# A residual stream kept without its mean, with column 129 for the mean and sums of squares on ScalarE

## The edit

The stream from block A's second sub-layer on is kept with its mean subtracted, in tiles 130 wide: column 0 holds the constant sqrt(128 * eps), columns 1 to 128 the centred features, column 129 the mean's share. To keep it centred, the weights and biases that write into the stream are centred over their output side on ScalarE (`centre`: a copy with an accumulated sum, then a bias of that sum), which also gives them a 129th column. Four norms of each lane then take their variance as a sum of squares of columns 0 to 128 with ScalarE's `Square` and its accumulator (`square`); two stay on bn_stats. Block B's weights are no longer centred on the input side. `x1` is centred by a GpSimd addition (`x1c`). `h` no longer subtracts a mean. The root in the group norm is 8 instructions instead of 10. The orders (`TURNS_TAKEN`) and the warm-up matmuls (`WARM_STEPS`, 21 before, 28 after) are set anew.

```diff
-WARM_STEPS = {("turn", A, 0): 3, ("gturn", A, 0): 4, ("x2turn", A, 0): 1, ("ffn2", A, 0): 1,
-              ("turn", A, 1): 2, ("gturn", A, 1): 4, ("x2turn", A, 1): 3, ("ffn2", A, 1): 1,
-              ("hturn", B, 0): 2}
+WARM_STEPS = {("turn", A, 0): 5, ("qk", A, 0): 2, ("wo", A, 0): 2, ("ffn2", A, 0): 5, ("turn", A, 1): 1,
+              ("carry", A, 1): 1, ("gturn", A, 1): 5, ("x2turn", A, 1): 2, ("gturn", B, 0): 2,
+              ("hturn", B, 0): 1, ("wo", B, 1): 1, ("score", B, 1): 1}
...
-    "vector": ("x1 var_ret q k gate mask0 mask1 heads roots t2 norm0 norm1 x2 var_f2 x3 var_mod h srep "
-               "rank weigh x4",
-               "var_ret q k gate um mask0 mask1 heads t2 norm0 norm1 x2 var_mod h srep rank weigh x4"),
-    "scalar": ("xt_ret v tanh qt kt um y gt xt_f2 xt_mod act0 act1 tanh_w act2 act3 base",
-               "xt_ret v qt kt tanh sq gt xt_mod base act0 act1 tanh_w act2 act3"),
-    "gpsimd": ("xb root_f1 root_ret um_sum gw gb late x2b root_f2 root_mod scales",
-               "root_ret um_sum roots0 roots1 root_mod scales"),
+    "vector": ("x1 var_ret q k gate mask0 mask1 heads roots t2 norm0 norm1 x2 x3 h srep rank weigh x4",
+               "q k gate um mask0 mask1 heads t2 norm0 norm1 x2 h srep rank weigh x4"),
+    "scalar": ("xt_ret v tanh qt kt um centre1 y centre2 gt xt_f2 ss_mod xt_mod act0 act1 tanh_w act2 act3 base",
+               "xt_ret ss_ret v qt kt tanh sq gt ss_mod xt_mod base act0 act1 tanh_w act2 act3"),
+    "gpsimd": ("xb root_f1 root_ret x1c um_sum gw gb late x2b root_f2 root_mod scales",
+               "root_ret late um_sum roots0 roots1 root_mod scales"),
...
-    "scalar": "010000011111010011000000101010110100110111101000010001111111",
+    "scalar": "0100010010111100010101010101000101100100010111011110000100010011111111",
...
                     else:
                         attend_b(b, half)
-
-                    if blk == A and b == 0 and half:
-                        pe.wait_ge(s["late_in"], 16)
-                        nc.tensor.matmul(bank(b, 3), cen, w_qkv1, start=True, stop=True)
-                        nc.tensor.matmul(bank(b, 2, 0, VF), cen, w_g1, start=True, stop=True).then_inc(s["cen_1"], 1)
...
+            def centre(dst, w, signal, scale=1.0, down=-1.0 / P, parts=P):
+
+                nc.scalar.activation(spent[0:parts, :], w, ACT.Copy, scale=down, accum_out=dst[:, P:W]) \
+                    .then_inc(s["act_step"], 1)
+                steps[0] += 1
+                act.wait_ge(s["act_step"], steps[0])
+                nc.scalar.activation(dst[:, 0:P], w, ACT.Identity, bias=dst[:, P:W], scale=scale).then_inc(s[signal], 1)
+
+
+            def square(b, src, j, dst, signal, done, n):
+                wait(act, done, b, n)
+                ins = nc.scalar.activation(sq[b][:, j * W:(j + 1) * W], src[b][:, j, 0:W], ACT.Square, accum_out=dst[b][:, j:j + 1])
+                if j == NT - 1:
+                    ins.then_inc(s[signal, b], 1)
...
-                    if b == 0:
-                        act.wait_ge(s["cen_1"], 1)
-                        nc.scalar.activation(w_g1, bank(b, 2, 0, VF), ACT.Copy, scale=0.5).then_inc(s["w_g1"], 1)
-                    if b == 0:
-                        nc.scalar.copy(w_qkv1, bank(b, 3)).then_inc(s["w_qkv1"], 1)
...
+                elif step == "centre1" and b == 0:
+                    act.wait_ge(s["w_ffn"], 1)
+                    centre(w_ffn2[:], w_ffn[:], "cent_ffn", ROOT_P, -ROOT_P / P)
+                    act.wait_ge(s["w_bias"], 1)
+                    centre(bias_c[:], bias_b, "cent_ffn")
+                elif step == "centre1":
+                    act.wait_ge(s["side_in"], 16)
+                    centre(w_o0c[:], w_o0, "cent_o0")
+                elif step == "centre2" and b == 0:
+                    act.wait_ge(s["mid_in"], 32)
+                    centre(browc[:], brow[:], "cent_mod", parts=1)
+                    for f in range(NF):
+                        centre(w2_c[:, f, :], w2_s[:, f, :], "cent_mod")
+                elif step == "centre2":
+                    act.wait_ge(s["late_in"], 16)
+                    nc.scalar.activation(w_g1, w_g1, ACT.Copy, scale=0.5 * ROOT_P).then_inc(s["w_g1"], 1)
+                    act.wait_ge(s["w_rest"], 2)
+                    for k in range(2):
+                        centre(w_o1c[:, k, :], w_o1[:, k, :], "cent_o1", gsize[:, 0:1], gsize[:, 1:2])
                 elif step == "xt_f2":
-                    keep_halves(b, xt[b], (1, 3), "turned", 2 * TURNS["f2", A] - 2, "xt")
+                    for j in range(NT):
+                        square(b, x2, j, ve, "ve", "x2", j + 1)
+                        if j % 2:
+                            half = j // 2
+                            wait(act, "turned", b, 2 * TURNS["f2", A] - 1 + half)
+                            nc.scalar.copy(xt[b][:, half * 2:half * 2 + 2, :], bank(b, (1, 3)[half], 0, 2 * P)
+                                           .rearrange("p (j n) -> p j n", j=2)).then_inc(s["xt", b], 1)
+                elif step == "ss_ret":
+                    for j in range(NT):
+                        square(b, x4, j, ve_ret, "ve_ret", "x", NT + j + 1)
+                elif step == "ss_mod":
+                    for j in range(NT):
+                        if blk == A:
+                            square(b, x3, j, ve, "ve", "x3", j + 1)
+                        else:
+                            square(b, x2, j, ve, "ve", "x2", NT + j + 1)
...
+                elif step == "x1c":
+                    wait(pool, "mean", b, 1)
+                    wait(pool, "x", b, NT)
+                    nc.gpsimd.tensor_tensor(x1c[b][:, :, 0:P], x1[b][:], x1c[b][:, :, P:W].to_broadcast((P, NT, P)), ALU.add) \
+                        .then_inc(s["x1c", b], 1)
...
-                    for turn in range(3):
-                        ordered(nc.vector.tensor_tensor(r2, r, r, ALU.mult))
-                        ordered(nc.vector.scalar_tensor_tensor(r2, r2, -0.5, v, ALU.mult, ALU.mult))
-                        ins = nc.vector.scalar_tensor_tensor(r, r2, 1.5, r, ALU.add, ALU.mult)
-                        if turn < 2:
-                            ordered(ins)
-                    ins.then_inc(s["grstd", b], 1)
+                    ordered(nc.vector.tensor_tensor(r2, r, r, ALU.mult))
+                    ordered(nc.vector.tensor_tensor(r2, r2, v, ALU.mult))
+                    ordered(nc.vector.scalar_tensor_tensor(r2, r2, -10.0 / 3.0, r2, ALU.add, ALU.mult))
+                    ordered(nc.vector.scalar_tensor_tensor(r, r2, 5.0, r, ALU.add, ALU.mult))
+                    ordered(nc.vector.tensor_tensor(r2, r, r, ALU.mult))
+                    ordered(nc.vector.scalar_tensor_tensor(r2, r2, -0.5 * ROOT_SIZE ** 2, v, ALU.mult, ALU.mult))
+                    nc.vector.scalar_tensor_tensor(r, r2, 1.5, r, ALU.add, ALU.mult).then_inc(s["grstd", b], 1)
...
                 elif step == "h":
+                    src = x3[b] if blk == A else x2[b]
                     wait(dve, "rstd", b, NORMS["mod", blk])
-                    nc.vector.scalar_tensor_tensor(nmr[b][:], mv[b][:, 0, :], -0.5, rstd[b][:], ALU.mult, ALU.mult) \
-                        .then_inc(s["nmr", b], 1)
-                    wait(dve, "nmr", b, n)
-                    for j in range(NT):
-                        nc.vector.tensor_scalar(h[b][:, j, :], src[:, j, :], rstd[b][:, j:j + 1], nmr[b][:, j:j + 1], ALU.mult,
-                                                ALU.add).then_inc(s["h", b], 1)
+                    for j in range(NT):
+                        nc.vector.tensor_scalar(h[b][:, j, :], src[:, j, 1:W], rstd[b][:, j:j + 1], ROOT_P, ALU.mult,
+                                                ALU.mult).then_inc(s["h", b], 1)
```

More of the change, by code:

```diff
@@ L29 @@
 ROOT_BITS = 0x5F3759DF
+ROOT_SIZE = 0.375
 BANK = 512
@@ L34 @@
 NH = S // HC
+W = P + 1
+ROOT_P = P ** 0.5
 A, B = 0, 1
@@ L51 @@
                "score up0 up1 row down0 up2 up3 down1 down2 down3 count rest"),
[1 row of a table removed]
-               "rank weigh x4",
[4 rows of a table removed]
-               "root_ret um_sum roots0 roots1 root_mod scales"),
[5 rows of a table added]
+               "root_ret late um_sum roots0 roots1 root_mod scales"),
 }
 TURNS_TAKEN = {
-    "tensor": ("01001010011000101101010010110101001111000000000001110010100101010111101001100011"
-               "11100111110000000110000001111111111111"),
-    "vector": "010100011100110000011010110010101110100000110010011100001101100110110110101111",
-    "scalar": "010000011111010011000000101010110100110111101000010001111111",
-    "gpsimd": "0011010001011000011111001001001111",
+    "tensor": ("00010100110010101100101010110010101101001000001011000011011000110011101010100011"
+               "11010111011000000001100001111111111111"),
+    "vector": "0010100111001100000011101101011001010010010011000011011010111010111011",
+    "scalar": "0100010010111100010101010101000101100100010111011110000100010011111111",
```

(90 more changed lines are left out.)

87 lines of the change are left out of this document (43 added, 44 removed).

## The computation

```python
def norm(x):                                   # layer norm, eps 1e-5
    return (x - mean(x)) / sqrt(var(x) + eps)

# block A
x = x + 0.5 * int4_ffn(norm(x))                # 128x128 weight + bias + low-rank term
x = x + retention_A(norm(x))                   # 8 heads of 16, group norm per head, gate, W_O
x = x + 0.5 * int4_ffn(norm(x))
x = x + 0.5 * mod_ffn(norm(x))
# block B
x = x + retention_B(norm(x))                   # 4 heads, values 64 wide, rms norm per head, gate, Wo
x = x + 0.5 * mod_ffn(norm(x))                 # output

def mod_ffn(h):    # scores = h @ w_router; the 256 best tokens of 512 get
    # sigmoid(score) * (gelu(h @ W1 + b1) @ W2 + b2); every token keeps h: h + that
```

## The kernel as it stood

| | |
|---|---|
| time, median of 3 runs | 137.33 us (136.54 to 137.49) |
| the profiled execution: its own time | 136.34 us |
| its span on the slowest core | 134.5 us (cores 131.4 to 134.5) |
| PE busy | 115.5 us (86%) x1737 |
| PEld busy | 89.5 us (67%) |
| DVE busy | 94.0 us (70%) x317 |
| ACT busy | 52.7 us (39%) x126 |
| POOL busy | 45.8 us (34%) x73 |
| chain that ended last, by engine | PE 66%, DVE 10%, DMA 7%, ACT 7%, issue 6% |

### Its profile

One profiled execution on the slowest core, in us unless ns is written; L12 is line 12 of the kernel. 1 busy time (PEld: TensorE's weight loads), 2 busy tenths in 40 slices (PEclk: granted clock), 3 DMA queues, 4 the chain that ended last, 5 costly groups with the idle time before them and its releaser, 6 DMA issues.

```text
span 134.5 us, 4171 instructions; the slowest of 8 cores (131.4 to 134.5 us)
## 1 busy us (share of the span) xinstructions
PE 115.5 (86%) x1737; PEld 89.5 (67%) x1737; DVE 94.0 (70%) x317; ACT 52.7 (39%) x126; POOL 45.8 (34%) x73
## 2 busy tenths in 40 slices
PE   6868999785959677799999999997985989999991
PEld 2245799564748344666689789886874956796690
DVE  0677899870793999966767918999488386874621
ACT  2201258960505121344722785107630084417520
POOL 2875180598700162634004001345322463040000
PEclk9999999999999999999999999999999599999999
DMA  2899980000000000000000000000000000002002
GB/s 89 236 278 291 314 330 37 5 7 0 7 5 5 0 0 0 0 5 2 0 0 0 0 0 5 5 5 0 5 0 5 0 0 2 5 0 78 0 5 78
DMA packets 2357, 6.06 MB, mean 45 GB/s; under 512 B 273, under 2 KB 1058, under 8 KB 2082
## 3 DMA queue, kind: packets, MB, share of 16 engines
q1 hardware_dynamic: 1874, 5.18, 12.0%
q10 hardware_dynamic: 464, 0.61, 1.6%
HBM read 5.27 MB, written 0.52 MB: 43 GB/s over the span
## 4 chain that ended last, share of the span: by engine, by line
PE 66%; DVE 10%; DMA 7%; ACT 7%; issue 6%; SPq 1%; POOL 1%; DVEq 0%; ACTq 0%
PE ps L369 11%; PE ps L261 11%; PE ps L357 11%; DMA xtin<-in_xt 7%; PE ps L350 4%; PE ps L422 3%; PE ps L519 3%; PE ps L538 3%; PE ps L326 3%; PE ps L242 2%; PE ps L303 2%; ACT t L633 2%; PE ps L234 2%; DVE h L1012 2%; DVE x L843 2%
## 5 line engine op out<-in xcount | busy, mean ns | idle before, releaser
L369 PEld LDWEIGHTS ps<-mid,work 128*128 128x128 f32 x128 | 15.8, 191 | 2.1 <-issue 1.4
L369 PE MATMUL ps<-mid,work 128*128 128x128 f32 x128 | 16.9, 277 | 0.0
L357 PE MATMUL ps<-xt,mid 128*128 128x512 f32 x32 | 15.9, 603 | 0.0
L592 ACT COPY xt<-ps 128x256 f32<-128x256 f32 x20 | 6.9, 376 | 22.8 <-PE ps L242 22.4
L717 POOL TENSOR_TENSOR rstd<-ve,mhalf 128x4 f32<-128x4 f32 x8 | 8.3, 1034 | 20.1 <-DVE ve L836 20.1
L692 ACT ACTIVATE work<-ps,mid 128x512 f32<-128x512 f32 x16 | 11.0, 688 | 8.1 <-PE ps L357 8.0
L379 PE MATMUL ps<-ones_b 128*128 128x512 bf16 x34 | 10.8, 431 | 1.3 <-POOL ones_b L731 1.3
L776 POOL TENSOR_TENSOR r_ret<-ve_ret,powers 128x8 f32<-128x8 f32 x4 | 6.5, 1636 | 12.6 <-DVE ve_ret L836 12.6
L261 PE MATMUL ps<-late,xt 128*128 128x256 f32 (+1 forms) x48 | 9.7, 348 | 0.9 <-ACT vv L624 0.9
L863 DVE TENSOR_TENSOR work<-ps,masks 128x1024 f32<-128x1024 f32 (+1 forms) x8 | 7.3, 952 | 4.3 <-PE ps L303 4.3
L1025 DVE SCALAR_TENSOR_TENSOR above<-ps,own,mid 128x512 bf16<-128x512 f32 (+3 forms) x16 | 7.8, 547 | 2.1 <-PE ps L551 2.1
(11 more groups left out here) (169 smaller groups left out, 258.7 us busy)
## 6 DMA issues: line engine op xcount, KB each, us to landing
rot<-in_rot SPq DMA_DIRECT2D x2, 1024.0 KB, 14.3
mid<-in_mid SPq DMA_DIRECT2D x1, 770.5 KB
late<-in_late SPq DMA_DIRECT2D x1, 512.5 KB, 14.6
xin<-in_x SPq DMA_DIRECT2D x2, 256.0 KB, 6.2
out_x<-yout SPq DMA_DIRECT2D x4, 128.0 KB, 1.7
lead<-in_lead SPq DMA_DIRECT2D x1, 256.0 KB, 3.0
xtin<-in_xt ACTq DMA_DIRECT2D x1, 256.0 KB, 5.9
w_qkvg<-in_wqkvg ACTq DMA_DIRECT2D x1, 256.0 KB, 7.1
```

Of the source, the lines that this page charges most:

```text
L357: nc.tensor.matmul(bank(b, k), w1_s[:, f, :], xt[b][:].rearrange("p j n -> p (j n)"), start=True, stop=True) \
L369: mm = nc.tensor.matmul(bank(b, k, j % 2 * P, P), hid[b][:, f, j * P:(j + 1) * P], w2_s[:, f, :], start=False, stop=(f == NF - 1), skip_gr ...
L592: nc.scalar.copy(to, bank(b, ks[half], 0, 2 * P).rearrange("p (j n) -> p j n", j=2)).then_inc(s[signal, b], 1)
```

## Forecast, written ahead of the run

Bounds: small dependent steps at block A's end (34 to 57 us), then nearly gapless TensorE matmuls. From 137.3 us, 5.1 gained (products 2.2, root 0.9, norms 2.0), 2.2 given back, 0.4 gained in block B: 134.0 us, range 131.6 to 136.6.

## Timing with the edit

The kernel now needs 4.2% less time.

The changed kernel takes 131.52 us (median of 6 runs, 131.13 to 132.33); the kernel before, with the runs beside it, 137.72 us. The ratio is 0.9575, 95% interval 0.952 to 0.963. The forecast was 134.0 us, 131.6 to 136.6: the direction was right, the gain nearly twice the forecast, and the median lies 0.1 us under the range. The profiled execution took 131.39 us, its span on the slowest core is 129.5 us (cores 126.7 to 129.5).

A forecast was written before the change was run, and what follows sets the result against it.

The forecast's parts named there:

- two norms on the chain: End of block A: squares on ScalarE shorten the wait behind the last tile, about 1.0 us per norm, 2.0 us together.
- The two centring products: End of block A: the products centring block B's weights come off the chain of waits, 1.76 + 0.43 = 2.2 us gained.
- The root, 0.9 us: End of block A: two of ten dependent instructions go, 0.45 us a lane, 0.9 us for both.
- ScalarE's price: ScalarE gets 53 more instructions, 22 us on top of 52.7, mostly in idle time; 2.2 us of the gain given back.
- The five centrings before lane 1's `y`: Block A, ScalarE: ten instructions, 4 us, between both lanes' `y` keep ScalarE busy when lane 1's attention ends; 1.2 us back.
- squares beside the copies: Squares ahead of the `xt` copies, with the output weight's centring between lane 0's two norms, give back 1.0 us.
- Block B, 0.4 us: In block B vector work falls away beside a full TensorE, worth 0.4 us net.
- The strongest way to the other side: ScalarE's in-order queue delays feed-forward and block B, some 0.4 us at a dozen hand-overs: 139 us; slower by over 1%: 0.10.

## Looking back

### Why the prediction was right in direction and short by 2.5 us

The forecast was 134.0 us (131.6 to 136.6), a gain of 3.3 us; measured were 131.5 us, a gain of 5.8 us against the 137.3 us that it started from. The terms, one by one:

- **Main cause: the norms off VectorE, together with new orders of the steps, for which the prediction had no term.** The stretch from lane 0's first head sums on VectorE (in the group norm of block A) to its `h` (the input of the routed feed-forward) fell from 17.2 to 13.4 us on cores at full clock. The prediction put two norms on the chain at 2.0 us: a variance lasts 1.6 us behind its last tile, squares on ScalarE leave one square and an accumulator. For the norm ahead of `h` that is what happened: the power for 1/std starts 0.68 us behind the last tile instead of 1.73. The norm ahead of that gained 0.4 us, 1.74 us for 2.12, as its last two squares stand behind a copy for which ScalarE waits on TensorE. With all of the changed work in the orders and with the warm-ups of before, the stretch was 15.4 us: 1.5 us of that gain lies where the two norms are, 0.3 us or more ahead of them. The other 2.0 us need the new orders (1.5 us of them with the old warm-ups), in which lane 0's stream behind its attention is computed ahead of lane 1's root and no longer behind it. Those orders don't work alone: with only the norms put back on VectorE in them the stretch was 17.4 us, since lane 0's norm then stood behind lane 1's root and TensorE stood still for 5.4 us, and the whole kernel took 145.1 us and more, longer than before. So the mechanism of this term and some 1.4 of its 2.0 us held, and most of the missing gain is what the early norms made possible in the orders.
- **The two centring products, 2.2 us: this step failed.** They stood on the chain of waits, but their removal gave nothing: with them put back the cores at full clock took the same time (126.7 to 127.4 us against 126.7 to 128.2). While they run, VectorE works on lane 1's masks for 2.36 us, and lane 0's head sums stand behind those. In the order of before they were worth nothing either: with the changed work in the old orders TensorE stood idle for 1.21 us in their place, waiting for ScalarE's squares, and VectorE waited 0.60 us for the sums, for 0.64 us with the products. The 1.76 us also came from a core with a granted clock of 0.81 from 34 to 38 us; at full clock they take 1.05 + 0.43 us.
- **The root, 0.9 us: held.** With the ten-instruction root put back the same stretch grew by 1.0 us on a core at full clock, 0.46 us of it by lane 0's root.
- **ScalarE's price, 2.2 us given back: the larger part did not come.** The added work was sized at 22 us, from `base` at 0.41 us each; ScalarE's busy time grew by 68.0 - 52.7 = 15.3 us, as a square takes 0.305 us and other work fell away. The five centrings before lane 1's `y` ended at 37.7 us on a core at full clock, and ScalarE then idled 2.30 us; lane 1's `y` waited for lane 0's `gt` copies, which the new order puts first. In the old orders ScalarE idled 1.52 us behind the centrings as well, so the 1.2 us for them did not come. The traces show this; no run took the centrings away. Of the 1.0 us for squares beside the copies, most came: it is the 1.74 us of the first norm above, for 0.68 us where nothing stands between the squares.
- **Block B, 0.4 us: too small.** From lane 0's score (the router's product) in block A to that in block B the changed kernel is 1.3 us shorter, in old orders not at all. TensorE, which the prediction took for full there, stood idle for 3.6 us of that stretch before and 2.6 us after (core 6); waits of 0.34 and 0.42 us for ScalarE's copies are gone. One choice of the new order shows its worth: with the transposes of block B's `h` moved behind lane 1's attention again, 1.9 us were lost by the end, 0.6 us of it up to the score, and TensorE waited 1.15 us for a copy of the score.
- **The warm-ups had no term.** With the old 21, in their old places, in place of 28, all eight cores of the profiled execution dropped to the lower clock for part of the time and the median was 133.4 us, 1.9 us more. At full clock the stretch up to `h` took 13.9 us with them, close to the 13.4 to 13.8 us of the changed kernel, so what they changed is the clock: six cores fell to the lower level near 50 us, for one with the 28. From 46 to 50 us TensorE was busy for 1.8 to 2.7 us on those six, and 2.4 to 2.9 us with the 28.

The strongest way to the other side, ScalarE's longer queue holding up the feed-forward for 139 us, did not occur: the stretch between the two scores got shorter, and behind block B's score it is 25.6 us before and after.

That the forecast came within 2.5 us is in part luck: 2.2 us counted for the products did not exist, and stood in for the orders, which were not counted. The terms overlap, as orders, norms and clock depend on each other, and don't add up to 5.8 us. Whether new orders made for norms on VectorE would have given part of the gain stays open; only one such order was run, and it was slower.

### What to carry to other kernels

Where two chains share an in-order engine, price an instruction taken from it twice: by the delay of its own chain in the old order (1.5 us here), and by the order that becomes possible without it (2.0 us more up to `h`). Put a cost on the chain of waits to the test against what the next consumer is doing at that moment: an instruction on the chain may only hide another engine's work. Read a duration on a core at full clock, and after a reorder look at every core's granted clock, not at the slowest core alone.

### What the runs showed of the hardware

A VectorE `tensor_scalar` stood still while GpSimd added two SBUF tensors: in the kernel before, four tiles of `h` took 2.28 us beside `x2b` (lane 1's stream with a bias added) and 1.30 us with `x2b` moved behind them; in the changed kernel the stall falls on the first instruction of lane 1's root, 0.71 us for 0.18. Core 6 after, and lane 0's same instruction without GpSimd beside it:

```profile
36.21 0.18 DVE L1024 TENSOR_SCALAR grstd<-gve 128x32 int32<-128x32 int32 x1
...
43.56 0.71 DVE L1024 TENSOR_SCALAR grstd<-gve 128x32 int32<-128x32 int32 x1
```

The Trainium skill ("SBUF — State Buffer", "Who interferes with whom") says that such an instruction can take the port pair that VectorE shares with GpSimd, and that whoever starts first holds it for the whole instruction while the other blocks. The traces agree: on core 5 before, the first two tiles of `h` took 0.34 us each, the third 0.53 us, started 0.02 us behind a short GpSimd instruction, and the fourth 1.32 us, started 0.03 us behind `x2b`; with `x2b` moved away the fourth took 0.33 us.

With one per-partition scalar and one constant, four tiles of `h` took 0.87 us; with two per-partition scalars 1.12 us where no GpSimd instruction held them up. The width of the source tile and the second operation changed too, so which of these counts is not shown. Squares with an accumulator followed each other every 0.30 us, the accumulator's reading (0.191 us) hidden beside the next.

TensorE's clock is granted core by core. After the change cores 0 and 6 did the same up to 34 us (TensorE busy 4.28 of the 6 us from 28 to 34 us on both, at a granted clock of 1.00); from 34 to 38 us the granted clock of core 0 was 0.56, so mostly the 1.2 GHz level, and that of core 6 stayed 1.00. What made the one fall is not shown. Which cores fall differs from run to run of the same kernel.
